# Recommender interaction tower: seven of 39 embedding fields looked up by one-hot matmuls instead of gathers

### What is the reference?

```python
e  = stack([tbl_f[ids[:, f]] for f in range(39)], axis=1)      # (512, 39, 16)
h1 = einsum('bfd,bqd,hfq->bhd', e, e,  W0)                       # 128 channels
h2 = einsum('bfd,bqd,hfq->bhd', e, h1, W1)                       # 128 channels
z  = concatenate([h1.sum(2), h2.sum(2), dense_ctx], axis=1)      # (512, 272)
y  = relu(relu(z @ W_top1 + b_top1) @ W_top2 + b_top2) @ W_top3
```

### What does the change do?

Fields 3, 7, 25, 27, 28, 30 (1,000 rows each) and 1 (1,250 rows) are no longer gathered. Their row numbers are computed for the whole batch, written to DRAM and read back on all partitions. VectorE compares them with a row number per partition, which gives one-hot tiles (128 table rows x samples, 58 tiles in all), and TensorE multiplies these with the tables' three bf16 parts. ScalarE copies the result out of PSUM, a DMA writes it to DRAM, and three DMAs a block bring it into rows of the stack. The first 128 samples are looked up before block 0, the other 384 in steps 0 and 1. A block then has eight gathers. Start-up work changes its place too: the zeroing of the diagonals and the rounding of W0 and of the dense part go from VectorE to ScalarE, some loads go to ScalarE's queue, and 16 idle matmuls after step 0 are left out. The diff, cut to its core:

```diff
-PER_QUAD = 10
-SLOTS = QUADS * PER_QUAD
+ONE_HOT = (3, 7, 25, 27, 28, 30, 1)
+HOT = len(ONE_HOT)
+PER_QUAD = (FIELDS - HOT) // QUADS
+FREE = 3 * PER_QUAD
+SLOTS = FIELDS + 1
+HOT_FIRST = 128
+HOT_REST = BATCH - HOT_FIRST
+HOT_RING = 6
+HOT_PAIRS = (HOT + 1) // 2
+HOT_AT = ((0, 1), tuple(range(2, HOT_PAIRS)))
...
         def _(sp):
-            sp.dma_start(id_data_sb[:], id_data).then_inc(ids_loaded, DMAS_IN)
+            sp.dma_start(id_first_sb[:], id_first).then_inc(ids_loaded, DMAS_IN)
+            sp.dma_start(hot_ids_sb[:], hot_ids).then_inc(hot_ids_loaded, DMAS_IN)
...
+            sp.wait_ge(hot_ids_step, 3)
+            sp.dma_start(rows_dram.rearrange("u (c b) -> (u c) b", c=ID_ROWS), hot_rows[:]) \
+                .then_inc(rows_saved, DMAS_IN)
...
+            sp.wait_ge(rows_saved, DMAS_IN)
...
+            sp.dma_start(hot_all[:, :, 0:HOT_FIRST], rows_on_all[:, :, 0:HOT_FIRST]) \
+                .then_inc(first_rows_spread, DMAS_IN)
+            sp.dma_start(hot_all[:, :, HOT_FIRST:], rows_on_all[:, :, HOT_FIRST:]) \
+                .then_inc(rest_rows_spread, DMAS_IN)
...
+            def save_hot(batch, evacuated):
+                sp.wait_ge(hot_ready, evacuated)
+                for odd in range(2):
+                    n = (HOT + 1 - odd) // 2
+                    sp.dma_start(hot_dram[odd::2, :, batch].rearrange("u m b -> m u b"),
+                                 hot_sb[64 * odd:64 * odd + PARTS * D, 0:n, batch]) \
+                        .then_inc(hot_saved, DMAS_IN)
+            save_hot(slice(0, HOT_FIRST), 2)
...
+            sp.wait_ge(hot_saved, 2 * DMAS_IN)
+            def place_hot(n, k):
+                sp.wait_ge(stack_ready, n + 1)
+                for s in range(PARTS):
+                    rows = slice(32 * s + FREE, 32 * s + FREE + HOT)
+                    sp.dma_start(stack[k % 2][rows],
+                                 hot_dram[:, s * D:(s + 1) * D, bass.ds(n * BLOCK, BLOCK)]) \
+                        .then_inc(hot_placed[k % 2], DMAS_IN)
...
-            place_diagonal(0, 0)
-            place_diagonal(1, 1)
-            with sp.Fori(1, BLOCKS // 2) as i:
-                for k in range(2):
-                    place_diagonal(2 * i + k, k)
+            place_hot(0, 0)
+            place_hot(1, 1)
+            sp.wait_ge(diag_zeroed, 2)
+            place_diagonal(0, 0)
+            place_hot(2, 0)
+            place_diagonal(1, 1)
+            place_hot(3, 1)
+            save_hot(slice(HOT_FIRST, BATCH), 2 + 2 * HOT_PAIRS - HOT % 2)
+            place_diagonal(2, 0)
+            sp.wait_ge(hot_saved, 4 * DMAS_IN)
+            with sp.Fori(2, BLOCKS // 2) as i:
+                for k in range(2):
+                    place_hot(2 * i + k, k)
+                    place_diagonal(2 * i + k - 1, k + 1)
+            place_diagonal(BLOCKS - 1, 1)
...
         def _(dve):
+            def hot_tile(t, u, k, batch):
+                if t >= HOT_RING:
+                    dve.wait_ge(one_hot_used, t - HOT_RING + 1)
+                n = batch.stop - batch.start
+                nc.vector.tensor_scalar(one_hot[t % HOT_RING][:, 0:n], hot_all[:, u, batch],
+                                        hot_iota_sb[:, k:k + 1], None, ALU.is_equal) \
+                    .then_inc(one_hot_ready, 1)
...
             def early_step(n):
                 take_lo(n, 1, n == 0)
+                split_squares(n)
+                for p in HOT_AT[0]:
+                    hot_pair(p)
                 take_rest(n + 1, n + 1, False)
-                split_squares(n)
...
         def _(act):
             def early_step(n):
                 take_hi(n, 1, n == 0)
-                take_first(n + 1, n + 1, 0, n == 0)
                 square(n, n, n == 0)
                 square_hi(n, n, n == 0)
+                for p in HOT_AT[0]:
+                    hot_pair(p)
+                take_first(n + 1, n + 1, 0, n == 0)
...
         def _(pe):
+            def hot_placed_for(k, use):
+                pe.wait_ge(hot_placed[k % 2], HOT_DMAS * (use + 1))
+            def hot_lookup(t, p, out_, n):
+                for u, k in pair_tiles(p):
+                    pe.wait_ge(one_hot_ready, t + 1)
+                    half = slice(64 * (u % 2), 64 * (u % 2) + PARTS * D)
+                    nc.tensor.matmul(
+                        out_[half], hot_parts[:, hot_first_tile[u] + k].rearrange("p s d -> p (s d)"),
+                        one_hot[t % HOT_RING][:, 0:n], start=(k == 0), stop=(k == hot_tiles[u] - 1)) \
+                        .then_inc(one_hot_used, 1)
+                    t += 1
...
                 turn(n - 1, n + 1)
                 first = isinstance(n, int) and n == EARLY
                 if not last and not first:
+                    hot_placed_for(k + 1, half + 1)
                     place_outer(n + 1, k + 1, 0, False)
...
             pe.wait_ge(select_loaded, 2 * DMAS_IN)
-            pe.wait_ge(dense_split, 2)
             keep_warm(10)
+            pe.wait_ge(hot_split, 3)
+            for p in range(HOT_PAIRS):
+                cols = slice(p % 4 * HOT_FIRST, (p % 4 + 1) * HOT_FIRST)
+                hot_lookup(tiles_before(p), p, outer_ps[:, p // 4, cols], HOT_FIRST)
+            pe.wait_ge(hot_ready, 2)
+            hot_placed_for(0, 0)
             place_middle(0, 0, True)
...
-            keep_warm(16)
             pe.wait_ge(w1_loaded, DMAS_IN)
```

More of the change, by code:

```diff
@@ L34 @@
+import itertools
 from contextlib import ExitStack
@@ L44 @@
 I32 = mybir.dt.int32
+I16 = mybir.dt.int16
 ALU = mybir.AluOpType
@@ L85, with dlrm_cin_tower @@
 DMAS_IN = 16
-def dlrm_cin_tower(nc, table, id_data, select, place, ident, w0_ab, w0_ba,
-                   w1, wtop1, wtop1_dense, b1, wtop2, b2, wtop3, dense, out):
+HOT_FIRST = 128
+HOT_REST = BATCH - HOT_FIRST
+HOT_RING = 6
+HOT_PAIRS = (HOT + 1) // 2
+ID_ROWS = BATCH // 64
+HOT_AT = ((0, 1), tuple(range(2, HOT_PAIRS)))
+def dlrm_cin_tower(nc, hot_tiles, table, id_first, id_rest, hot_table, hot_ids, hot_bounds, hot_iota,
+                   select, place, ident, w0_ab, w0_ba, w1, wtop1, wtop1_dense, b1, wtop2, b2, wtop3, dense, out):
     with ExitStack() as ctx:
@@ L98, in sem @@
             return ctx.enter_context(nc.semaphore(name))
-        id_data_sb = sb("id_data_sb", [P, 4, BLOCKS, PER_QUAD], I32)
+        id_first_sb = sb("id_first_sb", [P, 4, CHUNK_BLOCKS, PER_QUAD], I32)
+        id_rest_sb = sb("id_rest_sb", [P, 4, BLOCKS - CHUNK_BLOCKS, PER_QUAD], I32)
+        hot_first_tile = [sum(hot_tiles[:u]) for u in range(HOT + 1)]
+        hot_parts = sb("hot_parts", [P, hot_first_tile[-1], PARTS, D], BF16)
+        hot_ids_sb = sb("hot_ids_sb", [HOT * ID_ROWS, 64], I32)
+        hot_wrap = sb("hot_wrap", [HOT * ID_ROWS, 64], F32)
+        hot_wrapped = sb("hot_wrapped", [HOT * ID_ROWS, 64], F32)
+        hot_rows = sb("hot_rows", [HOT * ID_ROWS, 64], I16)
+        hot_bounds_sb = sb("hot_bounds_sb", [HOT * ID_ROWS, 2], F32)
+        hot_iota_sb = sb("hot_iota_sb", [P, max(hot_tiles)], F32)
+        hot_all = sb("hot_all", [P, HOT, BATCH], I16)
+        hot_sb = sb("hot_sb", [P, HOT_PAIRS, BATCH], BF16)
+        zero_sb = sb("zero_sb", [P, 1], F32)
+        rows_dram = nc.dram_tensor("rows_dram", (HOT, BATCH), I16).ap()
+        hot_dram = nc.dram_tensor("hot_dram", (HOT, PARTS * D, BATCH), BF16).ap()
         rows_sb = sb("rows_sb", [P, (BLOCKS - 2 * CHUNK_BLOCKS) * PER_QUAD], I32)
@@ L145, in dlrm_cin_tower @@
         sums = sb("sums", [P, 2, SLOTS, CHUNK], F32)
-        z2_sb = sb("z2_sb", [P, CHUNK], F32)
-        top1_sb = sb("top1_sb", [P, M1, CHUNK], F32)
-        top2_sb = sb("top2_sb", [P, M2, CHUNK], F32)
+        spare = sums[:, 1].rearrange("p f b -> p (f b)")
+        spare_at = itertools.accumulate([0] + 2 * [(TILES + 1) * H] + 2 * [hot_first_tile[-1] * D])
+        spare_at = list(spare_at)
+        w0_ab_sb, w0_ba_sb = (spare[:, spare_at[i]:spare_at[i + 1]]
+                              .rearrange("p (t h) -> p t h", h=H) for i in range(2))
+        hot_table_sb, hot_left = (spare[:, spare_at[i]:spare_at[i + 1]]
+                                  .rearrange("p (t d) -> p t d", d=D) for i in range(2, 4))
+        z2_sb = sb("z2_sb", [P, CHUNK], F32)
+        one_hot_sb = sb("one_hot_sb", [P, HOT_RING * HOT_REST // 2], F32)
+        one_hot = [one_hot_sb[:, i * HOT_REST // 2:(i + 1) * HOT_REST // 2].bitcast(BF16)
+                   for i in range(HOT_RING)]
+        top1_sb = one_hot_sb[:, 0:M1 * CHUNK].rearrange("p (m b) -> p m b", b=CHUNK)
+        top2_sb = one_hot_sb[:, M1 * CHUNK:(M1 + M2) * CHUNK].rearrange("p (m b) -> p m b", b=CHUNK)
         outer_ps = psum("outer_ps", [P, OPERANDS - 1, COLS], F32)
@@ L159, in dlrm_cin_tower @@
         ids_loaded = sem("ids_loaded")
+        rest_ids_loaded = sem("rest_ids_loaded")
+        hot_ids_loaded = sem("hot_ids_loaded")
+        hot_table_loaded = sem("hot_table_loaded")
+        rows_saved = sem("rows_saved")
+        first_rows_spread = sem("first_rows_spread")
+        rest_rows_spread = sem("rest_rows_spread")
```

(152 more changed lines are left out.)

35 lines of the change are left out of this document (14 added, 21 removed).

### What did one profiled run look like?

How to read it: one execution, slowest core, us unless ns; L and a number is a source line. 1 busy time by engine, 2 the same in 40 slices (tenths; PEclk the granted TensorE clock), 3 DMA queues, 4 the chain that set the end, 5 groups by cost and what they waited for, 6 DMA issues and landing times.

```text
span 349.2 us, 4022 instructions
## 1 busy us (share of the span) xinstructions
PE 222.2 (64%) x1208; PEld 172.8 (49%) x1208; DVE 176.0 (50%) x254; ACT 168.8 (48%) x320; POOL 166.0 (48%) x166
## 2 busy tenths in 40 slices
PE   0076100252489887503758869448948999999997
PEld 0024000112257655303637657326837886888996
DVE  4946100040669998320355838216934996897200
ACT  1035000120479996201646657426926888897612
POOL 3777777773377787776271737670470000000000
PEclk9998755585679999756696989959976999999999
DMA  7911000000001111100010101010000000000000
GB/s 221 387 34 20 11 7 6 7 6 11 16 6 25 24 21 17 18 5 6 4 26 2 25 5 24 6 26 1 15 13 3 17 19 9 12 21 20 0 2 0
DMA packets 11184, 9.58 MB, mean 27 GB/s; under 512 B 5601, under 2 KB 10209, under 8 KB 11042
## 3 DMA queue, kind: packets, MB, share of 16 engines
q1 hardware_dynamic: 6050, 8.12, 7.3%
q0 software_dynamic: 5120, 1.29, 4.3%
HBM read 6.76 MB, written 0.00 MB: 19 GB/s over the span
## 4 chain that ended last, share of the span: by engine, by line
PE 41%; another core or an unknown queue 15%; issue 13%; ACT 10%; DVEq 9%; POOL 6%; DVE 3%; DMA 2%; ACTq 0%
DVEq L379 9%; PE top_ps L779 7%; POOL emb L294 6%; PE h_ps L730 4%; PE h_ps L731 4%; PE h_ps L737 4%; PE sums_ps L769 3%; ACT products_hi L489 3%; PE sums_ps L767 3%; PE outer_ps L719 3%; PE h_ps L907 3%; PE sums_ps L768 2%; PE turn_ps L753 2%; ACT sums L489 2%
## 5 line engine op out<-in xcount | busy, mean ns | idle before, releaser
L294 POOL DMA_INDIRECT emb<-table,chunk_rows x160 | 165.4, 1033 | 95.1 <-issue 46.3
L393 DVE TENSOR_TENSOR products_lo<-products,products_hi 128x1024 fp32r<-128x1024 f32 x64 | 59.2, 956 | 36.9 <-ACT products_hi L489 34.5
L382 DVE TENSOR_TENSOR products<-outer_ps,kept 128x1024 f32<-128x1024 f32 x32 | 38.8, 1212 | 73.4 <-issue 54.9
L489 ACT ACTIVATE sums<-sums_ps 128x320 f32 (+1 forms) x61 | 45.4, 744 | 45.0 <-remote 23.2
L489 ACT ACTIVATE products_hi<-products 128x1024 fp32r<-128x1024 f32 x64 | 52.3, 845 | 5.4 <-issue 2.8
L767 PE MATMUL sums_ps<-diag,h1t_hi 128*128 128x320 f32 x60 | 27.1, 452 | 39.0 <-ACT sums L489 37.4
L730 PE MATMUL h_ps<-products_hi,w_hi 128*128 128x512 f32 x96 | 42.8, 446 | 1.8 <-issue 1.8
L779 PE MATMUL top_ps<-sums,w_sb 128*128 (+1 forms) x234 | 37.5, 314 | 5.4 <-issue 4.6
L731 PE MATMUL h_ps<-products_hi,w_lo 128*128 128x512 f32 x96 | 40.0, 416 | 0.0
L779 PEld LDWEIGHTS top_ps<-sums,w_sb 128*128 128x128 f32 x234 | 35.3, 224 | 9.2 <-issue 7.3
L767 PEld LDWEIGHTS sums_ps<-diag,h1t_hi 128*128 128x128 f32 x60 | 12.7, 212 | 46.4 <-ACT sums L489 42.5
(11 more groups left out here) (103 smaller groups left out, 315.5 us busy)
## 6 DMA issues: line engine op xcount, KB each, us to landing
emb<-table,chunk_rows POOLq DMA_INDIRECT x160
diag<-emb_rows SPq DMA_DIRECT2D x128, 20.0 KB
w_sb<-w SPq DMA_DIRECT2D x1, 2496.0 KB
wtop_sb<-wtop SPq DMA_DIRECT2D x2, 512.0 KB
w_ab_sb<-w_ab SPq DMA_DIRECT2D x1, 448.0 KB
w_ba_sb<-w_ba SPq DMA_DIRECT2D x1, 448.0 KB
id_data_sb<-id_data SPq DMA_DIRECT2D x1, 320.0 KB, 3.1
wtop_dense_sb<-wtop_dense SPq DMA_DIRECT2D x1, 192.0 KB
```

Source lines behind the costliest of these rows:

```text
L294: nc.gpsimd.indirect_dma_start(emb[k][0:rows, j, :], None, table, bass.IndirectOffsetOnAxis(ap=chunk_rows[j_chunk][0:rows, at:at + 1], axi ...
L382: nc.vector.tensor_tensor(products[h][:, PIECES[0], :], second, others, ALU.mult) \
L393: nc.vector.tensor_tensor(products_lo[h][:, tiles, :], products[h][:, tiles, :], products_hi[h][:, tiles, :].bitcast(F32), ALU.subtract).t ...
L489: return nc.scalar.activation(out_, in_, ACT.Copy)
```

### What were the times without the change?

| | us |
|---|---|
| median of 3 runs | 374.26 |
| lowest, highest | 363.0, 377.86 |
| the profiled execution's own time | 350.99 |
| its span | 349.2 |

### What did the forecast say?

Gathers and what waits beside them were taken to bound the kernel until 260 us, then TensorE. 374 - 40 + 14 + 10 = 358, plus 4 for placements: 362 us, between 335 and 392.

### Faster or slower?

New time over old: 1.0303, so slower.

| | us |
|---|---|
| before, median of 10 runs (lowest, highest) | 370.31 (356.83, 379.79) |
| after, median of 10 runs (lowest, highest) | 372.01 (367.24, 376.42) |
| ratio after to before, 95% interval | 1.0303 (1.018 to 1.0426) |
| the profiled execution after, its span | 375.40, 373.3 |

The ratio is taken over undisturbed runs alone, and of the kernel before, whose runs scatter over 23 us, only the quickest count there; the medians of all runs differ by 0.5%. The change brought nothing, or cost up to 4%.

The account below looks back on a forecast made before the run.

Parts of the forecast that it names:

- the price of the new path: First lookup and start +14 us, second lookup +10 us, waits of the placements +4 us, set against the gathers' saving.
- The gain: GpSimd's gathers: 32 fewer at 1.24 us save 40 us, mostly on the path; a block of eight takes 9.9 us.
- The placements: The three DMAs a block that bring looked-up rows into the stack: their waits add 4 us.
- strongest way to slower: Placements queue on SyncE, land behind gathers; TensorE waits 3 to 4 us in 14 blocks, about 395 us; slower 0.38.
- The start: Before block 0: four transfers, 12 us, and 58 one-hot tiles, 12 us, less about 8 us of gathers: say +14.
- The second lookup: Steps 0 and 1: 58 tiles, 14 to 23 us of VectorE, half hidden in holes there: +10 us.
- The holes: All four compute engines idle in 40 to 57 us while gathers run, read as instructions arriving slowly.

### Why was the prediction wrong?

The main cause of the measured outcome: the way in which the other seven fields reach the stack costs 40 us, where the forecast had 28 us, and that eats all that eight gathers instead of ten give, 38 us by the medians. The kernel before with two gathers a block simply left out took 332.3 us against 370.4 us; the changed kernel took 372.0 us, where 362 us had been forecast, with faster as the likeliest side. The step that failed is the price of the new path, above all its term for the placements. The forecast also started from 374 us, where ten runs of the kernel before have 370.3 us; this hid 4 us of the miss.

- **The gain.** The forecast took 32 gathers at 1.24 us each, 40 us, to lie on the path. Its size held by the medians, 38.1 us, but that is in part luck. Against the quickest run of the kernel before, 349.8 us, the gain is 17.5 us. In the two traces the last gather starts 20.8 us earlier, as GpSimd stands 22.8 us longer before full buffers, and from block 7 to block 12 a block takes 18.1 us instead of 19.1 us, where the forecast had 12.4 us of gathers or some 11 us of compute (behind the last gather the kernel before takes 12 us a block). The trace of the kernel before is of a quick execution, 351.0 us; what makes the usual ones 20 us longer no trace shows.
- **The placements.** The forecast gave 4 us to the three DMAs a block that bring looked-up rows into the stack. This term was mis-sized: without those of the last twelve blocks the kernel took 360.9 us, 11.1 us less. They stand between the transpose of a block on VectorE and its first matmul on TensorE. While gathers run, that wait is hidden among others. Behind the last gather it is open, 6.6 us in three steps of the changed kernel's trace, and the clock is granted at 0.93 instead of 1.00 from 280 to 330 us. This was also the forecast's strongest way to slower, with 3 to 4 us in each of 14 blocks and 395 us; only the last blocks paid. The forecast's own terms would have made 400 to 414 us of it, and even its 395 us lay outside the stated range of 335 to 392 us.
- **The start.** The forecast had 14 us for the first lookup and its four transfers. This term was too small as well, as far as a remainder can show it: with the placements of the last twelve blocks and the second lookup both left out the kernel still stood 18 to 22 us above the 332.3 us. In the traces of these two kernels TensorE starts block 2 13.8 us later, close to the 14 us, and the end comes 18.5 us later. Two things had not been seen. Block 0's placement stood behind 3.5 MB of weight loads; with the loads issued first the kernel took 362.5 us, 9.5 us less, and this placement took 2.5 us from issue to use instead of 11.7 us. The Trainium skill, page "DMA: Bandwidth & Descriptors", section "Issuing engines are not separate DMA queues", says that DMAs all run on the same 16 engines and interleave whoever issued them. Here SyncE issued the loads and the placement, and in the trace the placement came behind the loads rather than among them: it was issued from 58.4 us on, its first packet started at 66.6 us, and the last one of the loads at 67.2 us. And the one-hot tiles, forecast at 0.2 us and seen at 0.17 us, needed 38 us instead of 10 us, because VectorE could run only six tiles ahead of TensorE's increments, which came late.
- **The second lookup.** Forecast at +10 us, half hidden in the holes of the first steps. Leaving it out too brought 7 to 11 us. This step held.
- **The holes.** The forecast read them as instructions arriving slowly. The runs speak against that. With a buffer for each tile in place of a ring of six VectorE wrote 51 of the 58 tiles in one piece of 8.9 us beside the gathers, and ScalarE, with one instruction left to start, started it 20 us after TensorE had done the work that it waited for and 4.4 us after the last gather had ended. With the gathers held back until the lookup was over, all 58 tiles ran in one piece of 9.7 us, but six matmuls of the second lookup, over at 56.8 us, raised their semaphore only at 82.1 to 82.2 us. In the kernel before, two matmuls over by 37.6 us raised theirs at 67.1 and 73.4 us. So it is the semaphore increments that are late, the steps by which a counter tells one engine that another is done. What they cost the changed kernel in all stays open: the kernel before has them too, and with the first lookup freed of them, by holding the gathers back, the kernel still took 371.4 us, as the 25 us came back in the second lookup.

Of the 40 us, the 11 us of the placements and the 7 to 11 us of the second lookup were each found by leaving the thing out. The 18 to 22 us of the start are what is left, so that the three make 40 us does not confirm them. This remainder also holds the start-up work that the change moved, the 16 idle matmuls that it left out and the placements of the first four blocks, none of which was measured by itself. Not tried was a placement that is ready before the transpose of its block, or one issued from another engine than the loads, nor a lookup without any semaphore between TensorE and VectorE.

### What carries over to other kernels?

Price a saving and its substitute by separate runs: a kernel that simply leaves the removed work out gives the whole gain, and what the real change falls short of it is what its new path costs, here 40 us. Where a kernel's runs scatter by 20 us, as those of the kernel before did, the gain is no surer than that. A transfer that was put between two engines of a chain was cheap here as long as gathers ran, and it showed its full length behind the last of them. A chain with many hops between engines was stretched from 10 to 38 us where a stream of gathers ran beside it, and large loads are better issued before a small transfer that a block waits for.

### What did the runs show of the hardware?

While gathers were issued back to back, increments from TensorE reached their semaphores late: 28 to 36 us for three matmuls of the kernel before (for one of the three only its reader's start tells it), 20 us for the last of the first lookup with a buffer for each tile. In the first lookup of the changed kernel VectorE's tiles started at 20.11, 21.53, 22.96, 23.66 and 25.07 us, that is in steps of 0.7 us or twice that. It did not set in at once (13 us after the first gather in the changed kernel, 25 to 30 us in the kernel before and in the one with the gathers held back) and ended a few us after the gathers paused. As far as the semaphore records go in the traces of the kernel before, of the changed kernel and of the two just named, ScalarE's increments were never late (within 0.1 us), VectorE's only with a buffer for each tile, by up to 3.7 us, and TensorE's were on time again behind the last gathers. Which part of the chip holds the increments back no run here shows.
